# Reordering TensorE's work inside one attention unit: score pairs ahead of keyed fills, transposes behind value matmuls

## What was changed

Inside a unit every score pair `item(i)` goes ahead of the keyed fill it used to follow: the order K0 I0 K1 I1 W K2 I2 K3 I3 K4 becomes I0 K0 I1 K1 W I2 K2 I3 K3 K4. The wait for the placed maxima goes behind I0, and the two transposes go behind the value matmuls of the unit (`weigh(unit, g, uu, 0)`).

```diff
                     for uu in range(UNITS):
                         unit = UNITS * (NG * b + g) + uu
-                        if uu == 0:
-                            pe.wait_ge(max_placed, 64 * (NG * b + g + 1))
...
+                        item(0)
+                        if uu == 0:
+                            pe.wait_ge(max_placed, 64 * (NG * b + g + 1))
                         keyed(unit, g, uu, 0)
-                        item(0)
+                        item(1)
 
                         if uu == 1 and not (first and g == 0):
                             pe.wait_ge(out_ready, NG * b + g)
                         if uu == 3 and not (last and g == NG - 1):
                             pe.wait_ge(max_copied, NG * b + g + 2)
                         keyed(unit, g, uu, 1)
-                        item(1)
                         if not (first and g == 0 and uu == 0):
                             weigh(unit - 1, (g if uu else g - 1) % NG, (uu - 1) % UNITS, 1)
+                        item(2)
                         keyed(unit, g, uu, 2)
-                        item(2)
+                        item(3)
                         keyed(unit, g, uu, 3)
-                        item(3)
                         keyed(unit, g, uu, 4)
 
+                        if uu == 0:
+
+                            wait(pe, out_copied, NG * b + g)
+                        weigh(unit, g, uu, 0)
                         if uu == 0 and not (first and g == 0):
                             pe.wait_ge(exp_done, 5 * unit + 4)
                             turn_out(NG * b + g, SINGLE)
                         if uu == 2 and not (last and g == NG - 1):
                             pe.wait_ge(exp_done, 5 * unit + 4)
                             turn_max(NG * b + g + 2)
-                        if uu == 0:
-
-                            wait(pe, out_copied, NG * b + g)
-                        weigh(unit, g, uu, 0)
```

## The computation

```python
# attention: b=4, l=512 queries, s=1024 keys, H=16 heads, E=16
scores = jnp.einsum('blhe,bshe->bhls', qp, kp)
attn = jax.nn.softmax(scale * scores, axis=-1)
out = jnp.einsum('bhls,bshd->blhd', attn, vp)
...
x = x + _L0_xattn_ref(_layernorm(x, axis=-1), ctx_1024, ctx_1024, ...)
x = x + _L0_ffn_ref(_layernorm(x, axis=-1), ...)   # 20 experts, gates of the top 2
```

## Where the time went without the edit

| what | before |
|---|---|
| median of 3 runs | 740.59 us (736.94 to 741.15) |
| the profiled execution: its time, its span | 738.33 us, 736.5 us |
| TensorE (PE) matmul busy | 672.0 us, 91% |
| VectorE (DVE) busy | 562.6 us, 76% |
| ScalarE (ACT) busy | 341.4 us, 46% |
| VectorE's maxima L917, 256 of 1219 ns | 295.4 us, idle before them 49.6 us |
| ScalarE's exponentials L830, 320 of 851 ns | 259.1 us, idle before them 99.8 us |

### Profiler output for the unedited kernel

The page is one execution under the profiler, slowest core; times in us unless marked ns, Lnnn a source line. Parts: engine busy times, 40 slices in busy tenths (PEclk is TensorE's granted clock), DMA queues, the critical chain, the costliest instruction groups (busy, mean ns, idle before and its releaser), DMA issues.

```text
span 736.5 us, 11371 instructions
## 1 busy us (share of the span) xinstructions
PE 672.0 (91%) x3649; PEld 392.0 (53%) x3649; DVE 562.6 (76%) x1007; ACT 341.4 (46%) x463; POOL 45.8 (6%) x38
## 2 busy tenths in 40 slices
PE   6878467999999999999999998879999999999997
PEld 5767222333333333333333334268888888888885
DVE  4887695889888989988989883178687677768665
ACT  4554004677777777777877886730400200110000
POOL 2000000000000000000000121123501000000000
PEclk9999655999999999999999999989999999999999
DMA  5998995145553345543345020223100000000000
GB/s 174 323 360 256 302 191 146 30 60 89 87 83 56 58 70 88 87 72 62 55 75 87 8 79 17 65 82 125 58 0 30 0 0 29 1 0 28 1 0 28
DMA packets 51780, 61.99 MB, mean 84 GB/s; under 512 B 14434, under 2 KB 37406, under 8 KB 51742
## 3 DMA queue, kind: packets, MB, share of 16 engines
q1 hardware_dynamic: 45406, 55.21, 32.8%
q10 hardware_dynamic: 6336, 6.29, 2.6%
HBM read 39.86 MB, written 21.23 MB: 83 GB/s over the span
## 4 chain that ended last, share of the span: by engine, by line
PE 63%; ACT 10%; DVE 10%; issue 4%; DMA 1%; SPq 0%; DVEq 0%; ACTq 0%
PE psum L1271 29%; PE psum L1174 11%; PE psum L1184 10%; ACT probs L830 9%; DVE max_part L917 8%; PE psum L1149 5%; PE psum L1211 2%; PE psum L1163 2%; DMA q_stack<-max_rows 1%; PE psum L1229 1%; PE psum L1155 1%; PE psum L1198 1%; ACT o_raw L818 1%; DVE total L1060 1%; PE psum L1221 0%
## 5 line engine op out<-in xcount | busy, mean ns | idle before, releaser
L917 DVE TENSOR_REDUCE max_part<-psum 128x2 f32<-128x1024 f32 x256 | 295.4, 1219 | 49.6 <-PE psum L1149 49.0
L830 ACT ACTIVATE probs<-psum 128x1024 f32<-128x1024 f32 (+1 forms) x320 | 259.1, 851 | 99.8 <-PE psum L1174 92.6
L1060 DVE SCALAR_TENSOR_TENSOR total<-psum,gates,total 128x256 f32<-128x256 f32 x320 | 137.4, 479 | 62.7 <-PE psum L1271 58.3
L1174 PE MATMUL psum<-q_stack,w_t 50*128 50x512 f32 x512 | 148.9, 481 | 17.9 <-ACT probs L830 7.3
L1174 PEld LDWEIGHTS psum<-q_stack,w_t 50*128 50x128 f32 x512 | 60.9, 188 | 155.2 <-ACT probs L830 128.6
L1149 PE MATMUL psum<-w_t,q_stack 48*128 48x512 f32 x512 | 124.5, 463 | 14.3 <-DVE max_part L917 8.5
L1184 PE MATMUL psum<-probs,w_t 128*17 128x512 f32 x1024 | 137.3, 608 | 0.0
L1271 PE MATMUL psum<-w_t,x_t 128*128 (+1 forms) x480 | 113.4, 395 | 0.0
L1271 PE MATMUL psum<-w_t,q_stack 128*128 (+1 forms) x480 | 110.5, 390 | 0.0
L1271 PEld LDWEIGHTS psum<-w_t,x_t 128*128 128x128 f32 x480 | 90.3, 190 | 19.0 <-issue 0.2
L1271 PEld LDWEIGHTS psum<-w_t,q_stack 128*128 128x128 f32 x480 | 89.7, 188 | 18.7 <-DVE total L1060 0.2
(11 more groups left out here) (109 smaller groups left out, 356.3 us busy)
## 6 DMA issues: line engine op xcount, KB each, us to landing
w_t<-k_parts SPq DMA_DIRECT2D x96, 128.0 KB, 4.7
k_parts<-stage SPq DMA_DIRECT2D x16, 512.0 KB, 7.8
q_stack<-q_parts SPq DMA_DIRECT2D x96, 64.0 KB, 3.9
w_raw<-in_L_ffn_We_dram SPq DMA_DIRECT2D x20, 256.0 KB, 4.8
v_parts<-v_stage SPq DMA_DIRECT2D x8, 544.0 KB, 8.9
w_t<-v_parts SPq DMA_DIRECT2D x16, 272.0 KB, 5.7
c_in<-in_ctx_dram ACTq DMA_DIRECT2D x8, 512.0 KB, 7.0
q_parts<-stage SPq DMA_DIRECT2D x8, 512.0 KB, 9.3
```

Of the source, the lines that this page charges most:

```text
L830: nc.scalar.activation(probs[:, uu % 2, at:at + count, :], psum[:, bank:bank + count, :], ACT.Exp, scale=SCALE).then_inc(exp_done, 1)
L917: nc.vector.tensor_reduce(max_part[:, group % 2, 2 * h:2 * h + 2, t, half:half + 1], psum[:, bank:bank + 2, :], AX_X, ALU.max).then_inc(sc ...
L1060: nc.vector.scalar_tensor_tensor(out=total[:, LT * c + u, :], in0=psum[:, EXPERT + u, e * D:(e + 1) * D], scalar=gates[:, c % 2, u, bass.d ...
L1174: last = nc.tensor.matmul(psum[:, KEYED + n - at if count == 2 else SINGLE, :], k_stack[held, g, h, st * P:(st + 1) * P], q_stack[held, g, ...
```

## Forecast, written ahead of the run

Bound: ScalarE's exponentials and TensorE's keyed fills exchanging two score banks. Per group 0.24 + 0.1 + 0.1 less perhaps 0.1, about 0.3 us, over 15 groups about 4.5 us on 740.6: 745 us, range 736 to 752.

## On the chip

Change in run time: +0.91%.

The changed kernel takes 745.63 us (median of 10 runs, 742.71 to 749.51) against 739.79 us before (10 runs): ratio 1.0091, 95% interval 1.0071 to 1.0110. It is slower by 5.8 us, or 0.9%. The profiled execution took 749.34 us, with a span of 747.6 us.

A forecast was written before the change was run, and what follows sets the result against it.

The forecast's parts named there:

- A unit without a transpose loses next to nothing: Before the next unit's first fill: the score pair goes into a gap, the fill comes about 0.05 us late or not at all.
- The third fill gains nothing: Between first and third fill: one score pair leaves, another (item 2) enters, so the third fill, which ScalarE also awaits, gains nothing.
- In unit 0 the pair adds 0.24 us: Transposes and value matmuls leave no gap before the next first fill; swapping them keeps 1.66 us, the pair adds 0.24 us.
- In unit 2 it adds 0.1 us: The unit with one transpose has only part of a gap, so the score pair costs about 0.1 us there.
- The late division costs 0.1 us in unit 1: The reciprocal starts near 324.9 instead of 324.18; the next unit's second fill waits for it, about 0.1 us more.
- 0.1 us comes back from fills that start warm behind a pair: Fills behind a score pair start warm, which takes perhaps 0.1 us off the sum for a group of four units.
- The sum: Over a group of four units: about 0.3 us; over the 15 groups that run in full, about 4.5 us.
- The other side, about 731 us: VectorE's late first pair sets the unit; an earlier pair saves about 0.15 us in 64 units; over 1% faster: chance 0.13.

## Review

### Why the prediction was near, and which terms were off

The forecast was 745 us; measured were 745.63 us against 739.79, slower by 0.9% (0.7 to 1.1%). The direction, the main causes and the units that pay were forecast rightly. That the number came so near is partly luck, as terms that were too large and terms that were too small cancelled.

The main cause: a group of 4 heads is worked off in four units of five fills each, and units 0 and 2 also hold transposes. There TensorE's row of work from the last fill to the next unit's first fill had no gap, or a small one, and the change puts a score pair into it. With the pairs alone moved ahead the kernel took 744.46 us, and 13 groups in the middle cost 5.07 us of the 5.82 that the whole change costs there. The second cause is the division of the output: with the transposes alone moved behind the value matmuls the kernel took 744.22 us and those groups cost 4.10 us. The two overlap in unit 1, where the late transposes cost 0.45 us alone but 0.22 behind a pair that has already made the first fill late.

- *A unit without a transpose loses next to nothing, since the pair fits the gap before the first fill.* The size held, the reason only in part: unit 3 takes 5.39 us instead of 5.38, and with the pairs alone moved unit 1 takes 5.39 as before. But the pair issues for 0.34 us there and not 0.24, which is 0.10 more than the gap (from the value matmuls to the next fill 1.32 us instead of 1.22). What makes up for it is that the last fill comes 0.10 us earlier in the unit, the warm start below.
- *The third fill gains nothing, as one pair leaves its stretch and another enters.* It held: 2.11 us from first to third fill before, 2.12 after (unit 0, means). With one pair taken back behind the first fill and item 2 left ahead of the third, that stretch was 2.72 us instead of 2.40 in unit 1, and unit 3 was 0.34 us longer.
- *In unit 0 the pair adds 0.24 us.* The mechanism was right, the size was not. The pair issues for 0.34 us: it is the first after transposes or value matmuls, and 0.24 is the price of a pair that follows a fill. But about 0.19 us comes back, as the third exponential starts 2.57 us after the first fill instead of 2.76 (means): 0.10 of it as in every unit, the rest because one pair less stands ahead of the previous unit's value matmuls, so that the copy of the output starts 1.92 us after the first fill instead of 2.26. Net 0.15 us with the pairs alone moved, and 0.09 in the whole change, since transposes behind value matmuls give back 0.06.
- *In unit 2 it adds 0.1 us.* Measured 0.14 (5.46 to 5.60), and 0.24 with the pairs alone moved; the transpose behind the value matmuls gives 0.10 back. The forecast had left this swap at nothing.
- *The late division costs 0.1 us in unit 1.* This is the term that was too small: 0.22 us (5.39 to 5.61). With the output's transposes alone put back, unit 1 is at 5.39 again. The wait was sized well, for the second fill comes 0.59 us after the first instead of 0.48 (means). What was left out is that a fill that had to wait issues for 0.43 us instead of 0.33, and value matmuls, the next pair and the third fill stand behind it in program order. So the third fill is 0.22 us late, and ScalarE is idle for 0.81 us instead of 0.53 ahead of its exponential.
- *0.1 us comes back from fills that start warm behind a pair.* It comes back in every unit and not once in a group. A fill of two matmuls issues for 0.24 us behind a pair and for 0.34 behind value matmuls, and from the third to the last fill it takes 1.52 us instead of 1.62. In units 1 and 3 this pays for the part of the pair that doesn't fit the gap; in unit 2 it turns 0.34 us into 0.24.
- *The sum.* Forecast were 0.3 us by 15 groups, measured 0.45 us by 13; the 15th group, which has other work in it, takes 25.22 us before and 25.23 after. The sums, 4.5 and 5.8 us, are close since the count was generous where the size was small. That 5.8 us is also the difference of the medians should not be read to the tenth: with the output's transposes put back the medians differ by 5.8 us as well, while those groups lose 3.68.
- *The other side, about 731 us: VectorE's late first pair is what sets the unit.* It fell, though VectorE was close behind. In the chain that ended last, its reductions have 8% of the span before and 2% after: the change did take them off, and nothing was gained. In the kernel before, the fourth pair waits for VectorE until 305.87, but the fifth fill at 306.42 waits for ScalarE's exponential, which ends at 306.37. And the last fill's 0.10 us doesn't come from VectorE's early start, for it stays with the first pair put back behind the first fill (1.52 us from third to last fill in units 1 and 3). VectorE's idle time before its maxima hardly moves (49.6 us before, 47.2 after).

The Trainium skill, page "PSUM — Partial Sum Buffer", section "Engine vs sequencer instructions", says that matmuls start and complete in program order while a weight load may overlap those in work. The trace of the changed kernel agrees: in unit 2 the pair's matmuls start at 322.44, the fill's weights are loaded from 322.54 on, and the fill's matmuls start only at 322.78. That is why a fill behind a pair has to wait for the pair's issue, 0.34 us here.

### What to carry to other kernels

Work moved ahead on an in-order engine is free only where the engine stands idle in that place: check the stretch of every kind of unit, the ones with the rare extra work above all, since here the pair cost nothing net in the units without a transpose, and in the others 0.34 us of issue, of which 0.24 and 0.15 stayed with the pairs alone moved. When a transpose or another producer is moved later, follow its whole loop (here reciprocal, multiply, then a fill that reuses the bank) to the next instruction of the same engine that waits for it, and charge what stands behind that wait too. When two parts of a change delay the same chain, their costs don't add: 5.07 and 4.10 us alone were 5.82 together. And when a few microseconds are sought in a time that scatters by as much, compare the period of a repeated unit between traces: it repeats to about 0.1 us here.

### What the runs showed of the hardware

The granted clock rose at different times in executions with the same work ahead of it. The keyed pass begins at half clock (0.50, the level of 1.2 GHz). In windows of 6 us, with busy time and count of PE, PEld, DVE, ACT and POOL, then granted clock, DMA share and GB/s, the kernel with the output's transposes put back had nearly full clock after 126 us:

```profile
126.00:132.00 6.00, 5.34 (x34) 2.04 (x32) 5.25 (x7) 4.05 (x5) 0.00 (x0) 0.88 0.00 0
132.00:138.00 6.00, 5.61 (x39) 2.19 (x38) 4.76 (x6) 4.31 (x6) 0.00 (x0) 1.00 0.00 0
```

and the whole change, in its profiled execution, not before 137 us:

```profile
126.00:132.00 6.00, 5.73 (x26) 1.99 (x26) 4.49 (x5) 3.12 (x5) 0.00 (x0) 0.50 0.00 0
132.00:138.00 6.00, 6.00 (x27) 1.79 (x21) 2.85 (x5) 2.44 (x3) 0.00 (x0) 0.53 0.00 0
```

TensorE was busy for 5.94 of the 6 us before 126 in both. The first group took 23.93 us in the one and 28.25 in the other, while their later groups differ by 0.16 us each.

The start of the first fill also lies between 114.7 and 119.1 us in the six traces. It waits for the DMA that places the maxima, and starts 9.5 to 13.7 us after the last of these transfers was issued. With the transposes alone moved, nothing ahead of this fill differs from the kernel before, and it started at 117.7 us instead of 114.7. Together the two spreads are as large as the whole effect of the change, and are the likely reason for the spread of single runs (742.7 to 749.5 us). Whether the change shifts them on average was not tried.
